# Per-batch maximum and sum across partitions on GpSimd instead of TensorE, and the last group's hidden statistics ahead of its down products

### What does this kernel compute?

```python
x = x + xattn0(layernorm(x), ctx)      # A
x = x + ffn0(layernorm(x))             # B
x = x + xattn1(layernorm(x), ctx, ctx) # C
x = x + ffn1(layernorm(x))             # D, E

def xattn0(encoder_hc, decoder_hq, w_sim, b_sim, W_qv, b_qv):     # A
    w1, w2, w3 = (w_sim[:d], w_sim[d:2 * d], w_sim[2 * d:])
    Sim = (encoder_hc @ w1)[:, :, None] + (decoder_hq @ w2)[:, None, :] + einsum('bid,bjd->bij', encoder_hc * w3, decoder_hq) + b_sim[0]
    A = softmax(Sim, axis=2)
    hq_hat = einsum('bij,bjd->bid', A, decoder_hq)
    Batt = softmax(max(Sim, axis=2), axis=1)      # over the 256 tokens of a batch
    hc_bar = einsum('bi,bid->bd', Batt, encoder_hc)[:, None, :]
    feats = concatenate([encoder_hc, hq_hat, encoder_hc * hq_hat, encoder_hc * hc_bar], axis=-1)
    return feats @ W_qv + b_qv

def ffn1(x, W_fc, ln_w, ln_b, W_proj):                            # D, E
    h = gelu(einsum('btd,hd->bth', x, absmean(W_fc)))
    mu, var = mean and variance of h over its 512 units
    h = (h - mu) * rsqrt(var + 1e-05) * ln_w + ln_b
    return einsum('bth,dh->btd', h, absmean(W_proj))
```

### What does the change do?

In chain A, the transposition of the maxima, the product that spreads them and the product that sums the exponentials are gone from TensorE. VectorE reduces the four columns of a group to two (one a batch), GpSimd's `partition_all_reduce` makes the maximum and later the sum across the 128 partitions, and one such reduction is made at the start on a constant. For the last group alone, the plain sum of the gelu outputs is added up by GpSimd and VectorE and summed over the units by TensorE together with the square sum, both before the group's down products; its variance comes from these, and its output is stored in two halves. The lists of calls of all engines are put into another order; the diff shows their beginning and end.

```diff
...
+        mxp, mxb, gmax = small("mxp"), sb("mxb", [P, NG, 2]), sb("gmax", [P, NG, 2])
+        msh, eb, ebb = small("msh"), small("eb"), sb("ebb", [P, NG, 2])
...
+        gs, ssb2, sst2 = sb("gs", [P, GC]), sb("ssb2", [P, 2, P]), sb("sst2", [P, 2, GT])
...
+            def store_half(g, b):
+                sp.wait_ge(E["x"], GT * g + 2 * b + 2)
+                sp.dma_start(out[2 * g + b, :, :].rearrange("(p t) d -> p (t d)", t=2), xg(g)[:, b * 256:(b + 1) * 256]).then_inc(stored, 16)
...
-            for g in range(NG):
+            for g in range(LAST):
                 store(g)
-            sp.wait_ge(stored, 16 * NG)
+            for b in range(2):
+                store_half(LAST, b)
+            sp.wait_ge(stored, 16 * (NG + 1))
...
+                pool.wait_ge(S0["const"], 2)
                 pool.memset(ones[:, :], 1.0).then_inc(S0["const"], 1)
-                pool.memset(m4d[:, :, :], 0.0).then_inc(S0["const"], 1)
+                pool.partition_all_reduce(eps2[:, :], eps[:, 0:2], P, bass.bass_isa.ReduceOp.max)
...
+            def max_over_tokens(g):
+                pool.wait_ge(A["mxb"], g + 1)
+                pool.partition_all_reduce(gmax[:, g, :], mxb[:, g, :], P, bass.bass_isa.ReduceOp.max).then_inc(A["gmax"], 1)
+
+            def sum_over_tokens(g):
+                pool.wait_ge(A["ebb"], g + 1)
+                pool.partition_all_reduce(esum[:, g, :], ebb[:, g, :], P, bass.bass_isa.ReduceOp.add).then_inc(A["esum"], 1)
...
+            def add_gelus_01():
+                pool.wait_ge(Dd["gel"], HC * LAST + 2)
+                e = gel[LAST % 2]
+                pool.tensor_tensor(gs[:, :], e[:, 0, :], e[:, 1, :], ALU.add).then_inc(Dd["gs01"], 1)
...
             constants()
             rstd(A, nA, 0)
             rstd(A, nA, 1)
+            max_over_tokens(0)
             normalise(A, pA, rsA, aA, 0)
+            sum_over_tokens(0)
             rstd(A, nA, 2)
+            max_over_tokens(1)
             normalise(A, pA, rsA, aA, 1)
+            sum_over_tokens(1)
...
             add_squares_23(6)
+            add_gelus_01()
+            rstd_hidden(5)
             add_out_bias(6)
-            rstd_hidden(5)
-            add_squares_23(7)
+            add_out_bias(7)
             rstd_hidden(6)
-            add_out_bias(7)
             rstd_hidden(7)
...
-                dve.tensor_reduce(mxA[:, g, :], simA[g % 2][:, :, :].rearrange("p t (b j) -> p (t b) j", b=2), AX_X, ALU.max,
-                                  negate=True).then_inc(A["mx"], 1)
+                dve.tensor_reduce(mxp[:, g, :], simA[g % 2][:, :, :].rearrange("p t (b j) -> p (t b) j", b=2), AX_X, ALU.max)\
+                    .then_inc(A["mxp"], 1)
+
+            def row_shift_A(g):
+                dve.wait_ge(A["mxp"], g + 1)
+                dve.tensor_scalar(mxA[:, g, :], mxp[:, g, :], -1.0, None, ALU.mult).then_inc(A["mx"], 1)
+
+            def pair_max(g):
+                dve.wait_ge(A["mxp"], g + 1)
+                dve.tensor_reduce(mxb[:, g, :], mxp[:, g, :].rearrange("p (t b) -> p b t", b=2), AX_X, ALU.max).then_inc(A["mxb"], 1)
...
-            def tile_max(g):
-                dve.wait_ge(A["mxT_mm"], g + 1)
-                dve.tensor_reduce(m4[:, g:g + 1], mxT_ps(g), AX_X, ALU.min).then_inc(A["m4"], 1)
-
-            def tile_max_diagonal(g):
-                dve.wait_ge(A["m4"], g + 1)
-                dve.tensor_scalar(m4d[0:4, g, :], ident[0:4, 0:4], m4[:, g:g + 1], None, ALU.mult).then_inc(A["m4d"], 1)
-
-            def batch_max(g):
-                dve.wait_ge(A["gm_mm"], g + 1)
-                dve.tensor_reduce(gmax(g), gm_ps(g).rearrange("p (t b) -> p b t", b=2), AX_X, ALU.min).then_inc(A["gmax"], 1)
-
             def batch_shift(g):
                 dve.wait_ge(A["gmax"], g + 1)
-                dve.tensor_tensor(msh[:, g, :].rearrange("p (t b) -> p t b", b=2),
-                                  gmax(g).unsqueeze(1).to_broadcast([P, 2, 2]),
-                                  mxA[:, g, :].rearrange("p (t b) -> p t b", b=2), ALU.subtract).then_inc(A["msh"], 1)
-
-            def batch_sum(g):
-                dve.wait_ge(A["hc_mm"], g + 1)
-                dve.tensor_reduce(esum[:, g, :], sum_ps(g).rearrange("p (t b) -> p b t", b=2), AX_X, ALU.add).then_inc(A["esum"], 1)
+                dve.tensor_tensor(msh[:, g, :].rearrange("p (t b) -> p t b", b=2), mxp[:, g, :].rearrange("p (t b) -> p t b", b=2),
+                                  gmax[:, g, :].unsqueeze(1).to_broadcast([P, 2, 2]), ALU.subtract).then_inc(A["msh"], 1)
+
+            def pair_sum(g):
+                dve.wait_ge(A["eb"], g + 1)
+                dve.tensor_reduce(ebb[:, g, :], eb[:, g, :].rearrange("p (t b) -> p b t", b=2), AX_X, ALU.add).then_inc(A["ebb"], 1)
 
             def batch_scale(g):
                 dve.wait_ge(A["esum"], g + 1)
                 dve.reciprocal(erec[:, g, :], esum[:, g, :]).then_inc(A["erec"], 1)
 
             def batch_mean(g):
+                dve.wait_ge(A["hc_mm"], g + 1)
...
+            def add_gelus_2():
+                dve.wait_ge(Dd["gs01"], 1)
+                dve.wait_ge(Dd["gel"], HC * LAST + 3)
+                dve.tensor_tensor(gs[:, :], gs[:, :], gel[LAST % 2][:, 2, :], ALU.add).then_inc(Dd["gs012"], 1)
+
+            def add_gelus_3():
+                dve.wait_ge(Dd["gs012"], 1)
+                dve.wait_ge(Dd["gel"], HC * LAST + 4)
+                dve.tensor_tensor(gs[:, :], gs[:, :], gel[LAST % 2][:, 3, :], ALU.add).then_inc(Dd["gs"], 1)
+
+            def add_squares_2():
+                dve.wait_ge(Dd["q01"], NG)
+                squares_done(dve, LAST, 3)
+                s = sq[LAST % 2]
+                dve.tensor_tensor(s[:, 0, :], s[:, 0, :], s[:, 2, :], ALU.add).then_inc(Dd["q012"], 1)
+
+            def add_squares_3():
+                dve.wait_ge(Dd["q012"], 1)
+                squares_done(dve, LAST, 4)
+                s = sq[LAST % 2]
+                dve.tensor_tensor(s[:, 0, :], s[:, 0, :], s[:, 3, :], ALU.add).then_inc(Dd["q"], 1)
+
+            def last_sums():
+                dve.wait_ge(Dd["ss_mm"], NG)
+                dve.tensor_scalar(ssb2[:, :, :], bank(KE).rearrange("p (a n) -> p a n", a=2)[:, :, 0:P], 1.0, None, ALU.mult).then_inc(Dd["ss"], 1)
+
+            def last_token_sums():
+                dve.wait_ge(Dd["ssT_mm"], NG)
+                dve.tensor_scalar(sst2[:, :, :], bank(KE).rearrange("p (a n) -> p a n", a=2)[:, :, P:2 * P]
+                                  .rearrange("p a (k r) -> p a k r", k=GT)[:, :, :, 0], 1.0, None, ALU.mult).then_inc(Dd["sst"], 1)
+
+            def last_sum_squared():
+                dve.wait_ge(Dd["sst"], NG)
+                dve.tensor_tensor(s2[:, LAST, :], sst2[:, 1, :], sst2[:, 1, :], ALU.mult).then_inc(E["s2"], 1)
+
+            def last_var():
+                dve.wait_ge(E["s2"], NG)
+                dve.scalar_tensor_tensor(va[:, LAST, :], sst2[:, 0, :], float(HID), s2[:, LAST, :], ALU.mult, ALU.subtract).then_inc(E["va"], 1)
...
+                if g == LAST:
+                    dve.wait_ge(E["out_mm"], GT * g + 2 * half + 2)
...
+            square_sums(6)
             hidden_var(5)
+            add_squares_01(7)
+            add_gelus_2()
+            add_squares_2()
             hidden_var_eps(5)
-            add_squares(6)
+            add_gelus_3()
+            add_squares_3()
+            token_square_sums(6)
             residual_out(5, 0)
-            add_squares_01(7)
             residual_out(5, 1)
-            square_sums(6)
-            token_square_sums(6)
             hidden_var(6)
-            add_squares(7)
+            last_sums()
             hidden_var_eps(6)
-            square_sums(7)
+            last_token_sums()
+            last_sum_squared()
+            last_var()
+            hidden_var_eps(7)
             residual_out(6, 0)
-            token_square_sums(7)
-            hidden_var(7)
-            hidden_var_eps(7)
             residual_out(6, 1)
             residual_out(7, 0)
             residual_out(7, 1)
...
-            def turn_max(g):
-                pe.wait_ge(A["mx"], g + 1)
-                need(pe, A["hc"], before_in_banks(g) + 1)
-                pe.transpose(mxT_ps(g), mxA[:, g, :], ident[:, :]).then_inc(A["mxT_mm"], 1)
-
-            def spread_max(g):
-                pe.wait_ge(A["m4d"], g + 1)
-                pe.matmul(gm_ps(g), ones[:, :], m4d[:, g, :], start=True, stop=True, skip_group_check=True).then_inc(A["gm_mm"], 1)
-
             def batch_sums(g):
                 pe.wait_ge(A["eb"], g + 1)
-                pe.matmul(sum_ps(g), ones[:, :], eb[:, g, :], start=True, stop=True, skip_group_check=True)
...
+            def last_unit_sums():
+                pe.wait_ge(Dd["q"], NG)
+                pe.wait_ge(Dd["gs"], 1)
+                pe.wait_ge(Dd["sst"], LAST)
+                for a, src in enumerate((sq[LAST % 2][:, 0, :], gs[:, :])):
+                    for k in range(GT):
```

(326 more changed lines are left out.)

417 lines of the change are left out of this document (183 added, 234 removed).

### What does the profiler show before the change?

How to read it: one execution, slowest core, us unless ns; L and a number is a source line. 1 busy time by engine, 2 the same in 40 slices (tenths; PEclk the granted TensorE clock), 3 DMA queues, 4 the chain that set the end, 5 groups by cost and what they waited for, 6 DMA issues and landing times.

```text
span 184.0 us, 4373 instructions
## 1 busy us (share of the span) xinstructions
PE 174.1 (95%) x1378; PEld 134.9 (73%) x1378; DVE 146.3 (80%) x617; ACT 140.7 (76%) x343; POOL 93.8 (51%) x128
## 2 busy tenths in 40 slices
PE   6989999999999999999999999999899999999970
PEld 6668887867768768859767774785596878888860
DVE  2688999998866998878988889688976889854753
ACT  0546384887978879989989999998899995977600
POOL 2223340792094549537273638283366657466561
PEclk9999999999999999999999999999999999999996
DMA  5994000000000000000000000000100011011013
GB/s 157 305 386 155 4 0 0 5 2 0 4 0 0 4 4 0 2 4 0 0 5 0 0 4 2 0 2 0 59 2 4 0 57 59 5 57 57 4 57 114
DMA packets 5814, 6.97 MB, mean 38 GB/s; under 512 B 544, under 2 KB 4768, under 8 KB 5792
## 3 DMA queue, kind: packets, MB, share of 16 engines
q1 hardware_dynamic: 5648, 6.69, 10.9%
q10 hardware_dynamic: 144, 0.02, 0.1%
HBM read 4.60 MB, written 2.10 MB: 36 GB/s over the span
## 4 chain that ended last, share of the span: by engine, by line
PE 81%; DVE 6%; POOL 4%; issue 4%; ACT 3%; POOLq 1%; DVEq 0%; ACTq 0%
PE ps L1562 11%; PE ps L1414 8%; PE ps L1425 8%; PE ps L1341 7%; PE ps L1432 4%; PE ps L1403 4%; PE ps L1404 4%; PE ps L1377 4%; PE ps L1528 3%; PE ps L1529 3%; PE ps L1311 2%; PE ps L1444 2%; PE ps L1388 2%; PE ps L1320 2%; PE ps L1302 2%
## 5 line engine op out<-in xcount | busy, mean ns | idle before, releaser
L505 ACT ACTIVATE u<-ps,b_s,cols 128x512 f32<-128x512 f32 x64 | 46.5, 792 | 4.9 <-PE ps L1414 4.9
L1562 PEld LDWEIGHTS ps<-wc,gel 128*128 128x128 f32 x256 | 32.5, 191 | 3.5 <-issue 0.8
L1562 PE MATMUL ps<-wc,gel 128*128 128x129 f32 x256 | 34.0, 276 | 0.0
L522 ACT ACTIVATE gel<-ps 128x512 f32<-128x512 f32 x32 | 18.7, 602 | 3.4 <-PE ps L1562 2.1
L1425 PE MATMUL ps<-u,pack 128*32 128x512 f32 x128 | 16.8, 604 | 0.0
L1414 PE MATMUL ps<-xTB,pack 128*128 128x512 f32 x32 | 15.7, 613 | 0.0
L527 ACT ACTIVATE sq<-gel 128x512 f32<-128x512 f32 x24 | 15.0, 642 | 0.8 <-PE ps L1539 0.6
L330 POOL TENSOR_TENSOR rsE<-vc,neg_half 128x4 f32<-128x4 f32 x8 | 9.0, 1120 | 11.8 <-DVE vc L962 11.8
L335 POOL TENSOR_TENSOR sq<-sq 128x512 f32<-128x512 f32 x8 | 10.3, 1284 | 6.2 <-DVE sq L932 3.7
L317 POOL TENSOR_TENSOR xb<-X,bout 128x512 f32<-128x512 f32 x8 | 10.1, 1273 | 5.6 <-DVE X L867 4.9
L475 ACT ACTIVATE pA<-simA,mxA 128x64 f32<-128x64 f32 x32 | 10.8, 350 | 2.5 <-DVE mxA L796 2.5
(11 more groups left out here) (154 smaller groups left out, 465.9 us busy)
## 6 DMA issues: line engine op xcount, KB each, us to landing
X<-in_x SPq DMA_DIRECT2D x8, 256.0 KB, 6.6
out<-X SPq DMA_DIRECT2D x8, 256.0 KB, 2.1
cT<-in_ctxT SPq DMA_DIRECT2D x2, 256.0 KB, 4.3
CTX<-in_ctx SPq DMA_DIRECT2D x2, 256.0 KB, 5.9
pack<-in_pack SPq DMA_DIRECT2D x1, 448.0 KB, 6.3
wqv<-in_wqv SPq DMA_DIRECT2D x1, 256.0 KB, 4.9
wfc<-in_wfc SPq DMA_DIRECT2D x1, 256.0 KB, 6.6
wpj<-in_wpj SPq DMA_DIRECT2D x1, 256.0 KB, 6.6
```

The lines of the kernel that those rows point to most:

```text
L505: act.activation(u[:, c, :], s_ps[be], ACT.Relu, bias=b1_s[:, c:c + 1], scale=col(C_U1 + c)).then_inc(B["u"], 1)
L522: act.activation(gel[g % 2][:, c, :], bank((KP, KQ)[c % 2]), ACT.Gelu).then_inc(Dd["gel"], 1)
L1562: last = pe.matmul(o_pair[pair_of(g)][:, k // 2, k % 2, :], gel[g % 2][:, c, k * P:(k + 1) * P], wc[:, c, :], start=c == 0, stop=c == HC - ...
```

### How long did it take before?

| | |
|---|---|
| median of 3 runs | 186.22 us (185.91 to 188.54) |
| profiled execution, its own time | 185.85 us |
| its span | 184.0 us |
| TensorE busy | 174.1 us (95%) |
| VectorE busy | 146.3 us (80%) |
| ScalarE busy | 140.7 us (76%) |
| GpSimd busy | 93.8 us (51%) |
| granted TensorE clock | 0.991 of full speed |

### What was expected?

The prediction took TensorE's in-order queue, busy 95% of the span, as the bound, with room on GpSimd. Its sum was 186.2 - 2.6 - 1.8 + 1.0 = 182.8 us, given as 182.6, between 178.0 and 189.0.

### What happened to the run time?

| | before | after |
|---|---|---|
| median | 186.06 us (185.9 to 188.54, 4 runs) | 369.32 us (367.92 to 370.69, 4 runs) |
| span of the profiled execution | 184.0 us | 366.1 us |
| GpSimd busy | 93.8 us (51%) | 100.9 us (28%) |
| TensorE busy | 174.1 us (95%) | 209.9 us (57%) |
| granted TensorE clock, mean | 0.991 | 0.748 |

The time is 1.98 times that of before (95% interval 1.9636 to 1.9957). The page of after shows where: GpSimd has hardly more to do than before, no engine is full, and in the chain that ended last 60% is "issue", time in which an engine waited for nothing that the profile shows (4% before).

The account below looks back on a forecast made before the run.

Parts of the forecast that it names:

- the term of 1.0 us: GpSimd, 16 reductions of about 2 us delaying some rstd, plus a possible first code fetch: 1 us lost.
- The other side: GpSimd in attention: reductions of 4 us or more, 64 us in all, about 193 us; slower by over 2%: 0.21.
- The part on TensorE's queue: Three small products leave TensorE in each of eight groups: 4.4 us of queue time, about 2.6 us reaching the end.
- the 2.6 us: Share of TensorE's 4.4 us expected to reach the end; the rest lies where TensorE waits for evictions anyway.
- The term of the last group: At the end, variance worked out beside the four down products: span 182.2 instead of 184.0, 1.8 us gained.
- the 0.5: Last group on TensorE: one more set of eight sums and a turn, costing 0.5 us, products ending near 178.9.

Follow-up runs that it names:

- The last group's part alone, with VectorE's order mended: Kernel before plus only the last group's part, VectorE's low half of group 7 put back ahead of its sum of squares of group 5: 184.84 us, ratio 0.9934.

### Why was the prediction wrong?

The forecast was 182.6 us, within 178.0 to 189.0; measured were 369.32. (Its sum gives 182.8; calling that 182.6 is no rounding, but nothing hangs on it.)

**The step that failed: what a reduction on GpSimd costs.** The forecast took the reduction's own duration as the price (guessed at 2 us, 16 times), gave a fetch of its code at the start a share of 1 us, and let GpSimd rise from 94 to 126 us of busy time. All three are wrong, and so is the term of 1.0 us that the sum had for all of this, where 188.0 us were measured. The reduction takes 0.37 to 0.41 us and GpSimd's busy time rose only to 100.9 us, but GpSimd idles 221.8 us in 34 gaps of 5.7 to 9.1 us, one before each of 17 reductions and one before the first ordinary arithmetic behind each, because its code is changed in both directions: the compiled program has an entry that reloads it at each of the 34 places.

This is the cause of the measured outcome, by three runs. With the reductions replaced by an ordinary GpSimd product of the same two columns (which leaves the step across partitions out) and everything else of the change in place, the kernel took 181.32 us: 188.0 us go with the changes of code. With all reductions kept and three pairs of them made neighbours, so that 28 changes of code were left instead of 34, it took 342.94 us, and the second of two neighbours waited 0.35 us instead of about 6. With a single reduction on a constant added to the kernel before, at a time when GpSimd had nothing to do, the kernel went from 186.1 to 201.55 us. The last two are single executions, but the differences of 26 and 15 us are far beyond the 3 us or so over which the executions of one kernel spread here.

The 221.8 us of gaps cost 188 us of time. They took the place of 38 us of waits for data that GpSimd has with ordinary instructions (it idles 81.4 us there, and 43.4 us outside the gaps here). The rest reaches the end, since the other engines wait for GpSimd's work in chain A (rstd, softmax scaling, the two reductions) in every group, and its queue is in order. Up to 285 us in the span it was busy 54.9 us and in the gaps 221.8 us, together 277 of 285 us, so it was the bottleneck there with a busy share of 19%:

```profile
core 0: us, PE busy (x) PEld busy (x) DVE busy (x) ACT busy (x) POOL busy (x), PEclk, DMA share, GB/s
0.00:285.00 285.00, 134.98 (x758) 103.05 (x758) 85.93 (x399) 77.31 (x208) 54.89 (x97) 0.68 0.05 17
285.00:366.00 81.00, 74.92 (x589) 55.66 (x589) 63.03 (x216) 63.55 (x135) 46.04 (x47) 0.98 0.08 27
```

The Trainium skill, "GPSIMD Engine Reference", section 2.1 "Instruction dispatch", gives about 6 us (5.95 measured) for the first call to a freshly loaded kernel, with no instruction of its own in the profile. The trace agrees on the size on the way in (5.7 to 6.2 us before all but the first reduction), and shows that here each reduction is such a first call again; the way back took longer, 6.7 to 7.5 us, and 9.1 us the first time.

**The other side was named, but for another reason.** The strongest way to a slower kernel was given as reductions of 4 us or more and a time of 193 us. That GpSimd would become the queue in which rstd, scaling and batch sums stand is what happened; a duration of the reduction was not what filled it, and the time was off by 176 us. The idle row of GpSimd's start (3.31 us before its first rstd) was the place to ask what a fetch would take, both into the new code and back. One row could not price it, but "no row has a duration" called for a far wider range than one that ended at 189.

**The part on TensorE's queue was right in kind.** The forecast said that of 4.4 us of small products taken off TensorE some 2.6 us would reach the end, and that the last group's part would give 1.8 us. With ordinary instructions instead of the reductions both came to 4.8 us together (186.11 to 181.32), and TensorE was busy for 3.4 us less than before (170.7 against 174.1, at a granted clock of 1.0 against 0.991), where the forecast's terms give 3.9 (4.4 less 0.5). The last group's part alone, with VectorE's order mended, gained 1.2 us (184.84 against 186.07, ratio 0.991 to 0.9958). The difference, 3.6 us, is what TensorE's relief, VectorE's and the new order of chain A give together; it wasn't taken apart further, so the 2.6 us are not shown by themselves, and it contains reductions that take 0.20 us and not 0.4.

**The term of the last group was too large.** Forecast: TensorE's products end near 178.9, then 0.2 us and one pair of residuals of 0.6 us, then a store of 2.5 us. Measured with the last group's part alone and VectorE's order mended: products end at 179.75, the residuals at 180.59 and the span at 182.9 (2.3 us for the store) instead of 184.0. The tail behind the last product was as forecast (0.84 us); it is the product's end that came 0.85 us too late, and the span 0.7 us. TensorE's busy time grew by 0.45 us (174.12 to 174.57), as the 0.5 had it, but TensorE also waited 0.44 and 0.35 us for VectorE's copies of the square sums of group 5, since the new order puts the products that need them closer behind. The kernel before shows neither wait, and the forecast had none.

**A consequence that the forecast did not have.** TensorE stood idle for long stretches, and its granted clock fell to 0.68 on average over the first 285 us (between its levels of 1.2 and 2.4 GHz), and was 0.98 behind them. TensorE's busy time is 209.9 us where the same products took 170.7 us in the run with ordinary instructions instead of the reductions. How much of that reached the end was not isolated.

### What carries over to other kernels?

Before moving a small operation to GpSimd, ask whether it needs other code than its neighbours in that queue: here a reduction across partitions of 0.4 us cost 13 us for the two changes around it, as long as ordinary arithmetic stood on both sides. A call at the start to warm up doesn't help when the code is changed back; what helps is fewer alternations (neighbouring reductions share one change), or staying with the products on TensorE, which held its queue for some 0.55 us a group (an estimate from the 0.22 us between two weight loads in the kernel before, with the transposition taken as half of such a pair). In a profile, an engine with a small busy share and 6 us gaps ended by nothing but "issue" can be the bottleneck, however idle it looks.

### What did the runs show of the hardware?

- Over all runs with reductions, a change of GpSimd's code took 5.7 to 6.3 us into the reduction (7.0 to 7.3 us the first time) and 6.7 to 7.7 us back to ordinary arithmetic (8.7 to 9.1 us after the first reduction). Between two reductions there was none.
- The way back was needed for `TENSOR_TENSOR` and `TENSOR_SCALAR`. The four memsets behind the first reduction started at once (at 9.37, the reduction at 9.12), and the compiled list has no change ahead of them.
- The change doesn't wait for the data of the instruction behind it: for group 0's maximum the gap begins at 24.44, where the last rstd ended, while VectorE's result came at about 26.3. So it covers a part of a wait for data, and taking six away gave 26.4 us, less than their sum. In the compiled list, too, the entry of the change stands ahead of the wait for data wherever that wait is an entry of its own.
- `partition_all_reduce` over 128 partitions of two f32 columns takes 0.37 us for the maximum and 0.41 us for the sum by the profile; directly behind another reduction the maximum took 0.37 to 0.52 us.
